# Quantised attention: a tile's score banks regrouped from two, one and one to three and one

## The edit

A tile's scores now lie in a set of three adjacent banks (0 to 2 for even tiles, 3 to 5 for odd ones) and in bank 6, which all tiles share. ScalarE takes bank 6 first, in one exponential, and then the three banks in one; there are two exponentials in every tile, and no longer three in every third. TensorE writes the three banks of the next tile together, after the values' matmuls, and only when the last exponential of the tile two before is done. The maxima keep their sizes (one, two and one bank) and their order.

```diff
-        def qa_wide_banks(n):
-            return n % 2 * 2
-        def qa_single_banks(n):
-            return 4 + 2 * n % 3, 4 + (2 * n + 1) % 3
...
+        QS = 6
+        def qa_three_banks(n):
+            return n % 2 * 3
...
-            def qa_scores_early(n):
+            def qa_scores_three(n):
...
                 if n >= 2:
-                    pe.wait_ge(qa_exp_narrow, n - 1)
-                qa_score(n, qa_single_banks(n)[0], qa_chunk(n, False)).then_inc(qa_early, 1)
-
-            def qa_scores_late(n):
+                    pe.wait_ge(qa_exp_three, n - 1)
+                qa_score(n, qa_three_banks(n), 0).then_inc(qa_first, 1)
+                for j in (1, 2):
+                    ins = qa_score(n, qa_three_banks(n) + j, j)
+                ins.then_inc(qa_wide, 1)
+
+            def qa_scores_single(n):
                 if n >= 1:
-                    pe.wait_ge(qa_exp_narrow, n)
-                qa_score(n, qa_single_banks(n)[1], qa_chunk(n, True)).then_inc(qa_late, 1)
-
-            def qa_scores_wide(n):
-                if n >= 2:
-                    pe.wait_ge(qa_exp_wide, n - 1)
-                for j in range(2):
-                    ins = qa_score(n, qa_wide_banks(n) + j, j)
-                ins.then_inc(qa_wide, 1)
+                    pe.wait_ge(qa_exp_single, n)
+                qa_score(n, QS, 3).then_inc(qa_single, 1)
...
-            qa_scores_early(0)
-            qa_scores_wide(0)
+            qa_scores_three(0)
             for n in range(QT + LAG + 3):
                 if n < QT:
-                    qa_scores_late(n)
-                if n + 1 < QT:
-                    qa_scores_early(n + 1)
+                    qa_scores_single(n)
                 if LAG <= n < QT + LAG:
                     qa_values((n - LAG) // 2, (n - LAG) % 2)
                 if n + 1 < QT:
-                    qa_scores_wide(n + 1)
+                    qa_scores_three(n + 1)
                 if n >= 8 and n % 4 == 0:
                     qa_turn_z(n // 4 - 2)
...
+            def qa_max_three(n):
+                b = qa_three_banks(n)
+                dve.wait_ge(qa_first, n + 1)
+                v.tensor_reduce(qa_mx_at(n, 0), bank(b), AX_X, ALU.max).then_inc(qa_max, 1)
                 dve.wait_ge(qa_wide, n + 1)
-                v.tensor_reduce(qa_mx_at(n, 1), psum[:, b:b + 2, :].rearrange("p a b -> p (a b)"), AX_X, ALU.max
+                v.tensor_reduce(qa_mx_at(n, 1), psum[:, b + 1:b + 3, :].rearrange("p a b -> p (a b)"), AX_X, ALU.max
                                 ).then_inc(qa_max, 1)
+            def qa_max_single(n):
+                dve.wait_ge(qa_single, n + 1)
+                v.tensor_reduce(qa_mx_at(n, 2), bank(QS), AX_X, ALU.max).then_inc(qa_max, 1)
...
-                qa_exp_singles(n)
-                wide = qa_wide_banks(n)
-                qa_exponent(n, psum[:, wide:wide + 2, :].rearrange("p a b -> p (a b)"), 0, 1).then_inc(qa_exp_wide, 1)
+                qa_exponent(n, bank(QS), 1536, 1).then_inc(qa_exp_single, 1)
+                b = qa_three_banks(n)
+                qa_exponent(n, psum[:, b:b + 3, :].rearrange("p a b -> p (a b)"), 0, 0).then_inc(qa_exp_three, 1)
```

More of the change, by code:

```diff
@@ L209, in decoder_program @@
         qa_nb = at("qa_nb", WA + 37, [P, 2, TT])
-        qa_zp = at("qa_zp", WA + 38, [P, 3, TT, 3])
+        qa_zp = at("qa_zp", WA + 38, [P, 3, TT, 2])
         qa_z = at("qa_z", WA + 37.5, [P, 2, TB])
@@ L220, in decoder_program @@
         qa_words_in = [sem(f"qa_words_in{j}") for j in range(3)]
-        qa_wide, qa_early, qa_late = sem("qa_wide"), sem("qa_early"), sem("qa_late")
+        qa_first, qa_wide, qa_single = sem("qa_first"), sem("qa_wide"), sem("qa_single")
         qa_max, qa_nb_made, qa_zp_zero = sem("qa_max"), sem("qa_nb_made"), sem("qa_zp_zero")
-        qa_exp_narrow, qa_exp_wide = sem("qa_exp_narrow"), sem("qa_exp_wide")
+        qa_exp_single, qa_exp_three = sem("qa_exp_single"), sem("qa_exp_three")
         qa_rt_made, qa_pv, qa_oz = sem("qa_rt_made"), sem("qa_pv"), sem("qa_oz")
@@ L227, in decoder_program @@
         QC = HEADS * HALF
-        def qa_wide_banks(n):
-            return n % 2 * 2
-        def qa_single_banks(n):
-            return 4 + 2 * n % 3, 4 + (2 * n + 1) % 3
-        def qa_chunk(n, late):
-            early_bank, late_bank = qa_single_banks(n)
-            return 2 + int((early_bank < late_bank) == late)
+        QS = 6
+        def qa_three_banks(n):
+            return n % 2 * 3
         def qa_out_rows(hc):
@@ L436, in turn_k @@
                     sp.wait_ge(qa_wide, TT * (h - 1))
-                    sp.wait_ge(qa_late, TT * (h - 1))
+                    sp.wait_ge(qa_single, TT * (h - 1))
                 sp.dma_start_transpose(qa_ka[:, h % 2, :, :], qa_kt[:, h % 2, :, :, :].rearrange("p t a b -> p (t a b)")
@@ L444, in _ @@
                 h, t = divmod(n, TT)
-                sp.wait_ge(qa_exp_wide, n + 1)
+                sp.wait_ge(qa_exp_three, n + 1)
                 if n >= 3:
@@ L1054, in qa_mx_at @@
                 return qa_mx[:, h % 2, t, i:i + 1]
[L1056 to L1063, removed]
+            def qa_max_three(n):
+                b = qa_three_banks(n)
+                dve.wait_ge(qa_first, n + 1)
+                v.tensor_reduce(qa_mx_at(n, 0), bank(b), AX_X, ALU.max).then_inc(qa_max, 1)
                 dve.wait_ge(qa_wide, n + 1)
-                v.tensor_reduce(qa_mx_at(n, 1), psum[:, b:b + 2, :].rearrange("p a b -> p (a b)"), AX_X, ALU.max
+                v.tensor_reduce(qa_mx_at(n, 1), psum[:, b + 1:b + 3, :].rearrange("p a b -> p (a b)"), AX_X, ALU.max
                                 ).then_inc(qa_max, 1)
-            def qa_max_late(n):
-                dve.wait_ge(qa_late, n + 1)
-                v.tensor_reduce(qa_mx_at(n, 2), bank(qa_single_banks(n)[1]), AX_X, ALU.max).then_inc(qa_max, 1)
+            def qa_max_single(n):
+                dve.wait_ge(qa_single, n + 1)
+                v.tensor_reduce(qa_mx_at(n, 2), bank(QS), AX_X, ALU.max).then_inc(qa_max, 1)
             def qa_bias(n):
@@ L1083, in qa_inverse @@
                 h, c = hc // 2, hc % 2
-                dve.wait_ge(qa_exp_wide, TB * (hc + 1))
+                dve.wait_ge(qa_exp_three, TB * (hc + 1))
                 if hc >= 2:
@@ L1100, in _ @@
             dve.wait_ge(qa_vt, KT)
-            qa_max_early(0)
-            qa_max_wide(0)
+            qa_max_three(0)
             for n in range(QT + 2):
                 if n < QT:
-                    qa_max_late(n)
+                    qa_max_single(n)
                     qa_bias(n)
                 if n + 1 < QT:
-                    qa_max_early(n + 1)
-                    qa_max_wide(n + 1)
+                    qa_max_three(n + 1)
                 if n >= 5 and n % 4 == 1:
@@ L1413, in qa_exponent @@
                                     scale=qa_sq[:, t, h:h + 1], accum_out=qa_zp[:, h % 3, t, i:i + 1])
[L1415 to L1423, removed]
             def qa_take_out(hc):
```

## What the kernel has to compute

```python
q = _fq_sym(q * scale, axis=-1)          # per query and head, to 8 bits
k = _fq_sym(k, axis=-1)
v = _fq_sym(v, axis=2)
attn = jnp.einsum('bhqd,bhkd->bhqk', q, k)
attn = jax.nn.softmax(attn.astype(jnp.float32), axis=-1)
attn = _fq_unsigned(attn, axis=-1)       # divided by its largest value, rounded to 0..255
out = jnp.einsum('bhqk,bhkd->bhqd', attn, v)
out = jnp.transpose(out, (0, 2, 1, 3)).reshape(B, N, C)
return out @ Wp + bp
```

## The kernel as it stood

| | |
|---|---|
| time, median of 3 runs (lowest to highest) | 2067.82 us (2061.62 to 2068.18) |
| profiled execution: time, span of the trace | 2074.42 us, 2072.5 us |
| busy in the whole span: TensorE, VectorE, ScalarE, GpSimd | 84%, 59%, 45%, 20% |
| busy from 600 to 700 us: TensorE, VectorE, ScalarE, GpSimd | 67.84, 83.34, 74.01, 76.33 us |
| mean granted TensorE clock: whole run; 600 to 700 us | 0.929; 0.95 |
| transposing DMA of a tile's exponentials, issue to landing, median | 2.8 us |
| GpSimd's spreading of one tile | 1.893 us |
| chain that ended last, whole span | TensorE 55%, VectorE 17%, issue 8%, ScalarE 6%, GpSimd 5%, DMA 5% |

### Its profile

One profiled execution on the slowest core, in us unless ns is written; L12 is line 12 of the kernel. 1 busy time (PEld: TensorE's weight loads), 2 busy tenths in 40 slices (PEclk: granted clock), 3 DMA queues, 4 the chain that ended last, 5 costly groups with the idle time before them and its releaser, 6 DMA issues.

```text
span 2072.5 us, 20885 instructions
## 1 busy us (share of the span) xinstructions
PE 1730.8 (84%) x6864; PEld 885.8 (43%) x6864; DVE 1216.7 (59%) x2631; ACT 923.2 (45%) x1783; POOL 409.7 (20%) x298
## 2 busy tenths in 40 slices
PE   7999989994676677677899877887879888689997
PEld 3466644431333333333444333333334333255885
DVE  1377755594778788776555373455652455433555
ACT  0177720104767677676111231544532555614552
POOL 1000010005767677764200010000000000003000
PEclk9999999995989899889999987989989999979999
DMA  7133320005544444442300101112110111120001
GB/s 290 30 71 74 72 81 0 0 0 142 103 81 107 97 102 87 102 102 57 113 0 0 66 6 46 35 46 75 44 26 0 46 46 40 51 119 1 1 1 41
DMA packets 209338, 124.49 MB, mean 60 GB/s; under 512 B 192848, under 2 KB 192976, under 8 KB 206416
## 3 DMA queue, kind: packets, MB, share of 16 engines
q1 hardware_dynamic: 208944, 118.97, 22.5%
q10 hardware_dynamic: 288, 4.19, 0.6%
HBM read 43.43 MB, written 2.10 MB: 22 GB/s over the span
## 4 chain that ended last, share of the span: by engine, by line
PE 55%; DVE 17%; issue 8%; ACT 6%; POOL 5%; DMA 5%; SPq 3%; POOLq 0%; DVEq 0%; ACTq 0%
PE psum L518 33%; PE psum L803 5%; PE psum L575 4%; POOL qa_rt L1640 3%; PE psum L792 3%; DMA qa_words<-qa_r 2%; ACT qa_r L1412 2%; PE psum L774 2%; PE psum L555 2%; DVE qa_mx L1071 2%; PE psum L564 2%; PE psum L627 1%; DVE ca_rz L1257 1%; PE psum L674 1%; DVE x_tok L933 1%
## 5 line engine op out<-in xcount | busy, mean ns | idle before, releaser
L1412 ACT ACTIVATE qa_r<-psum,qa_nb,qa_sq 128x1024 uint8<-128x1024 f32 (+1 forms) x299 | 320.4, 1076 | 127.4 <-DVE qa_nb L1078 127.0
L627 PE MATMUL psum<-qa_ka,qa_qa 96*128 96x512 bf16 x512 | 171.5, 423 | 130.9 <-ACT qa_r L1412 112.8
L1640 POOL CAST qa_rt<-qa_words 128x2048 bf16<-128x2048 uint8 x128 | 242.3, 1893 | 145.8 <-DMA qa_words<-qa_r 119.1
L1220 DVE TENSOR_REDUCE ca_mx<-psum 128x1 f32<-128x512 f32 x256 | 169.0, 687 | 163.3 <-PE psum L774 161.4
L1065 DVE TENSOR_REDUCE qa_mx<-psum 128x1 f32<-128x1024 f32 x128 | 156.2, 1220 | 19.3 <-PE psum L627 19.0
L774 PE MATMUL psum<-ca_ks,ca_qs 97*128 97x512 f32 x256 | 114.6, 452 | 49.1 <-DMA ca_qs<-ca_qp 32.5
L664 PE MATMUL psum<-qa_rt,qa_v 128*32 128x256 bf16 x1024 | 146.2, 291 | 0.0
L1676 POOL TENSOR_TENSOR me_wgl<-me_wg,me_wgh 128x2048 fp32r<-128x2048 f32 x2 | 9.0, 4503 | 668.3 <-ACT me_wgh L1572 668.3
L792 PE MATMUL psum<-ca_qs,ca_ks 99*128 99x512 f32 x256 | 123.7, 485 | 19.8 <-ACT ca_e_hi L1549 16.7
L627 PEld LDWEIGHTS psum<-qa_ka,qa_qa 96*128 96x128 bf16 x512 | 31.3, 99 | 222.8 <-ACT qa_r L1412 167.5
L1549 ACT ACTIVATE ca_e_lo<-psum 128x512 f32<-128x512 f32 x128 | 73.1, 595 | 117.5 <-PE psum L792 115.5
(11 more groups left out here) (248 smaller groups left out, 3201.2 us busy)
## 6 DMA issues: line engine op xcount, KB each, us to landing
ca_ks<-ca_kp SPq DMA_DIRECT2D x96, 128.0 KB, 2.3
ca_qs<-ca_qp SPq DMA_DIRECT2D x96, 64.0 KB, 2.0
sa_qs<-sa_high SPq DMA_DIRECT2D x32, 128.0 KB, 2.3
sa_ks<-sa_high SPq DMA_DIRECT2D x32, 128.0 KB, 2.3
qa_ctx<-in_ctx SPq DMA_DIRECT2D x1, 4096.0 KB, 13.6
ca_ctx<-in_ctx SPq DMA_DIRECT2D x2, 2048.0 KB, 10.3
me_w<-in_me_w SPq DMA_DIRECT2D x2, 2048.0 KB, 9.1
x_feat<-in_x_feat SPq DMA_DIRECT2D x2, 1024.0 KB, 8.0
```

What stands on the lines that cost most here:

```text
L627: return mm(bank(b), qa_qa[0:3 * HD, h % 2, t, :], qa_ka[0:3 * HD, h % 2, k * 4:k * 4 + 4, :].rearrange("p a b -> p (a b)"), start=True, s ...
L1220: v.tensor_reduce(ca_mx[:, i // 2, i % 2:i % 2 + 1], bank(n % 2), AX_X, ALU.max).then_inc(ca_max, 1)
L1412: return s.activation(qa_r[:, n % 3, key:key + keys], scores, ACT.Exp, bias=qa_nb[:, h % 2, t:t + 1], scale=qa_sq[:, t, h:h + 1], accum_ou ...
L1640: g.tensor_copy(qa_rt[:, p % 3, :, n % 2 * P:(n % 2 + 1) * P].rearrange("p (b j) q -> p b j q", j=2), qa_words[:, n % 3, :, :].bitcast(U8) ...
```

## On the chip

New time over old: 0.9971, so close to no change.

The changed kernel took 2064.41 us (median of 20 runs, 2057.59 to 2071.59) against 2069.85 us for the kernel before in the same comparison: a ratio of 0.9971, 95% interval 0.9958 to 0.9984. It is faster by 0.3%: the medians differ by 5.4 us, the ratio amounts to 6 us, where 23 us were predicted. The profiled execution's span fell from 2072.5 to 2061.1 us; the traces differ by more than the medians, since the profiled execution of the kernel before (2074.42 us) was slower than its median and that of the changed kernel (2062.88 us) faster.

What follows compares the result with a forecast made beforehand. No engine was taken as full; VectorE came nearest, with 3.2 of 3.74 us a tile. ScalarE's average saving of 0.18 us over 128 tiles gave 23 us, from 2068 to 2045 us, range 2019 to 2066 us.

Steps and rivals of the forecast that it cites:

- the predicted 23 us: Over the stage's 128 tiles: ScalarE's saving of 0.18 us a tile on average, 0.18 x 128 = 23 us.
- TensorE's wait for GpSimd: In TensorE's queue before the last maximum's matmul: turning the reciprocals waits 31.3 us for GpSimd; rather grows as tiles come faster.
- The direction: Whole kernel: faster with chance 0.78, within 0.3% with 0.11, slower with 0.11.
- the terms: ScalarE per tile afterwards: 0.97 us for one bank and an estimated 1.82 us for three, 2.79 us in all.
- the path through DMA and GpSimd: From the late matmul through maximum, bias, exponentials, DMA and GpSimd to the turned reciprocals: shortens by ScalarE's saving only.
- the new wait of VectorE before its first maximum: Slower case: VectorE idles 0.6 us a tile there, wins 0.4 us at the last maximum; 2093 us; chance of slower 0.11.
- the sum: Over all tiles: 0.53 us less in a third of them, 0.18 us on average, times 128 gives 23 us.

## Review

### Why the predicted 23 us were 6

**The main cause.** The time that ScalarE was freed of counts only in part, about 10 of 23 us. Putting a third exponential back into every third tile of the changed kernel, 0.55 us each and 23 us in all, cost 1.0021 - 0.9971 = 0.5%, about 10 us (5 to 16). With ScalarE's work thus as before, the regrouped kernel took 1.0021 (0.9999 to 1.0044) of the kernel before, some 4 us more: the rest of the change gives nothing and may cost a little. The 6 us are these 10 less 4.

What paces the stage is for the most part something else: a loop of exponentials, transposing DMA, GpSimd's spreading and repeating, the turn on TensorE, the last matmul behind it, its maximum and its exponentials. Moving GpSimd's repeating of the reciprocals one tile earlier, and nothing else, took the kernel before from 2071.13 to 2039.52 us, and the changed kernel from 0.9971 to 0.9789 of the kernel before (2026.84 us). By the order of the program the exponentials of two tiles in four lie on this loop: those of the tile whose last matmul stands behind the turn, and of the next one, whose integers GpSimd spreads just before it repeats the reciprocals. ScalarE takes those of the other two while the DMA and GpSimd are at work. Half of 23 us would be 11.7 us, an estimate; the stage fell by 475.5 - 465.2 = 10.3 us in the traces. That the loop is the reason for the half is argued from this, not shown tile by tile. TensorE's wait for GpSimd rose from 40.7 to 49.1 us, so a part of what the other tiles gained was spent there.

**What was right.** The direction, which was forecast with a chance of 0.78; the terms (an exponential over three banks was estimated at 1.82 us with its read-out and measured 1.621 + 0.193 us); that the path through DMA and GpSimd shortens only by ScalarE's saving and that its wait would grow; and that the new wait of VectorE before its first maximum, since all three matmuls wait for the last exponential of the tile two before, would not outweigh the rest (24 us of waiting over the stage). That 2064.41 us lies within the stated 2019 to 2066 us is luck rather than merit: the upper end was 2 us below the time before of 2068 us, so that almost any gain falls into the range.

**The step that failed** is the sum: 0.18 us a tile times 128 tiles. A mean over all tiles was multiplied by the number of tiles, as if ScalarE's time lay on the path in each. The prediction had itself named TensorE's wait for GpSimd, and took it for a side term. Read as a loop, that wait says that the exponentials of two tiles in every four are taken while the next turn's reciprocals are still on their way, and that a saving there is taken up by the wait. In place of 23 us the saving was worth about 10 (5 to 16), and the regrouping itself, which the sum put at nothing, cost some 4 (0 to 9).

**How it could have been seen.** Of the last maximum's 54.2 us of waiting in the kernel before, 49.0 us fell on one tile in four, and the step from the last maximum before into that tile's took 4.80 us where the next three took 3.47, 3.67 and 3.09. A change that acts on every tile cannot be priced by a mean over tiles when one in four is set by something else. The chain of waits from 500 to 930 us said the same: GpSimd's spreading with 13.2% and the DMA before it with 10.6% stood above the last maximum's 7.7%.

**The new wait in the first maximum** is a smaller matter. With the next tile's three matmuls ahead of the values' matmuls the changed kernel took 0.9935 instead of 0.9971, while of the 16.5 us that left the first maximum's wait 12 us came back before the last maximum. With the reciprocals repeated earlier the same edit seemed even to lose (0.9825 against 0.9789, with overlapping intervals), and the last maximum's wait rose from 8.3 to 28.7 us: the values' and the turn's matmuls then both stand before the last matmul. So its price by itself is not known.

**With the loop out of the way,** by the earlier repeating in both kernels, the change gives 12.7 us by the medians (2039.52 - 2026.84) and 9.0 us of the stage by the traces (435.3 - 426.3), not 23. So the loop is not all that keeps the saving from counting. The busy time of the engines from 500 to 900 us shows how near VectorE's own work is (us and count of PE, PEld, DVE, ACT and POOL, then granted clock, DMA share and GB/s), for the kernel before, the changed kernel, the changed kernel with the third exponential put back, and the changed kernel with the earlier repeating:

```profile
core 0: us, PE busy (x) PEld busy (x) DVE busy (x) ACT busy (x) POOL busy (x), PEclk, DMA share, GB/s
500.00:900.00 400.00, 278.14 (x1460) 125.72 (x1461) 326.42 (x612) 291.32 (x525) 290.61 (x214) 0.90 0.47 98
```

```profile
500.00:900.00 400.00, 276.74 (x1492) 133.34 (x1492) 328.34 (x624) 283.49 (x461) 297.69 (x218) 0.94 0.48 99
```

```profile
500.00:900.00 400.00, 287.02 (x1459) 135.79 (x1457) 324.17 (x611) 290.43 (x522) 289.85 (x213) 0.89 0.48 98
```

```profile
500.00:900.00 400.00, 307.16 (x1647) 148.37 (x1647) 360.73 (x686) 312.06 (x508) 318.52 (x233) 0.93 0.51 108
```

VectorE is busy 328 of 400 us in the changed kernel and 361 with the earlier repeating, that is 90%; a further saving on ScalarE has little room there. That VectorE alone takes the missing 10 us was not shown.

**The clock was not separated.** In these rows TensorE's mean granted clock is 0.90 in the kernel before, 0.94 in the changed one and 0.89 with the third exponential put back. Executions of one and the same kernel differ with it: of 19 of the kernel before one at a mean of 0.939 took 2065.33 us, one at 0.926 took 2080.08 us. Their mean clock was 0.932, that of the changed kernel's 20 was 0.937. Whether the clock follows from the change or by itself made a part of the 5.4 us, and of the 10 us of the third exponential, stays open; the 31.6 us of the earlier repeating are twice the whole spread of those 19 (2064.53 to 2080.82 us).

**On TensorE's queue** the Trainium skill (page "TensorE: Matmul & The Clock Gate", section "Step-by-step: what each phase is for") says that the "MATMULs themselves stay in program order" and that only weight loads are pulled ahead. The score matmul behind a waiting turn agrees: in one group of the changed kernel the turn waited until 717.19 us, and the score matmul, whose bank ScalarE had freed at about 714.6 us, began at 718.27 us.

### What to carry to other kernels

Before a saving per tile is multiplied by the tiles, sort the waits by the tile's place in the longest period of the program (here four tiles); if they gather in one place, price the loop that ends there and not the mean. A small piece of work that another engine does rarely, such as a reciprocal's turn, can hold an in-order queue for longer than the work it stands before: issue its producer as early as its inputs allow. Here that was worth 31.6 us on the kernel before, five times what the change gave.

### What the runs showed of the hardware

ScalarE's exponential from PSUM grew by the same step for each further bank: 0.778, 1.199 and 1.621 us for 512, 1,024 and 1,536 columns, with 0.19 us each for reading the accumulator.

Matmuls into different columns of the array did not always start in program order by the records. In the changed kernel with the reciprocals repeated earlier and the next tile's three matmuls put ahead of the values', the program has the values' eight matmuls (line 652) and then the turn's four (line 662, eight in the records); the timeline of TensorE shows a turn's matmul ahead of the values' last three:

```profile
695.43 0.72 PE L652 MATMUL psum<-qa_rt,qa_v 128*32 128x256 bf16 x5
695.88 0.30 PE L662 MATMUL psum<-ident,qa_rzrep 128*32 128x128 f32 x1
695.99 0.27 PE L652 MATMUL psum<-qa_rt,qa_v 128*32 128x256 bf16 x1
...
696.23 0.71 PE L662 MATMUL psum<-ident,qa_rzrep 128*32 128x128 f32 x5
696.88 0.39 PE L620 MATMUL psum<-qa_ka,qa_qa 96*128 96x512 bf16 x1
```

That differs from the Trainium skill's sentence on program order quoted above, as far as recorded starts can tell; the ends are modelled. The score matmul (696.88 us), which uses all columns, came behind both.
